# Attention scores scaled in the masking pass and kept in separate tiles, with the row maximum moved to a step of its own

### Which function is being tuned?

```python
# layer A, 12 heads of 32 channels
h = layernorm(x)
scores = q @ k.T * 384 ** -0.5 + 2 * adj            # q, k from h; per head
scores = where(any(scores != 0, axis=-1), scores, -inf)
x = x + (nan_to_num(softmax(scores)) @ v) @ Wo.T + bo

# layer B, 3 experts of 128 channels, causal
h = layernorm(x)
gate = softmax(relu(h @ Wg1 + bg1) @ Wg2 + bg2)     # top 2 of 3, softmax again -> w
q, k = h @ Wqk + bqk                                # the q of expert 0 gets a 3-tap convolution over tokens
y[e] = softmax(causal(q[e] @ k[e].T * 128 ** -0.5)) @ v[e]
x = x + (y * w) @ Wp + bp
```

### Which lines change?

- The custom pass of a score step of layer A now multiplies by `s_unit` as well, so that the scores leave it in natural units, and writes to one of three tiles `raw_score`, by c, in place of `S`. It frees the bank itself.
- The scaling of the minima (`sbias`) is gone: the exponential on ACT reads `raw_score`, takes `smin` as its bias and -1 as its scale, and writes `S`. It signals after every step, not once for three.
- The row maximum is a DVE step of its own, `A.smax.b.c`, placed later in DVE's list. A score step waits for the exponential and the row maximum of the same c of the graph before.
- The two layer norms on GpSimd negate the mean in an extra small operation and normalize with add and mult in place of subtract and mult. The adjacency is scaled with mult and mult by 1.0 in place of one mult.
- The second part of the gate leaves out one reduction and one subtraction (the exponential now takes the gates themselves), and the third part leaves out a copy.
- Semaphore increments that nothing waited for (`apart`) are gone, in all places.

The diff, cut to its core: the declarations of the small tiles, the other removals of `apart` and the handing over of names are left out.

```diff
@@ -104,13 +104,15 @@
         A.mix.3 B.mix.2 B.turn.3 B.mix.3
     """,
     "dve": """
-        A.score.0.0 A.score.0.1 A.v.0 A.score.0.2 A.v.1 B.hT.0 B.hT.1 B.hT.2 A.score.1.0 A.norm.0
-        A.ln1 A.v.2 A.v.3 A.score.1.1 B.conv B.v.0 A.score.1.2 A.score.2.0 B.v.1 B.v.2 A.score.2.1
-        B.v.3 A.mix.0 B.gate.0 A.norm.1 B.gate.1 A.score.2.2 A.proj.0 A.hT.0 A.hT.1 A.hT.2 B.score.0
-        B.gate.2 B.norm.0 B.score.1 A.qk.0 A.score.3.0 A.score.3.1 B.norm.1 A.qk.1 A.qk.2 A.norm.2
-        A.score.3.2 A.ln2.0 A.mix.1 A.qk.3 B.score.2 A.qk.4 A.qk.5 A.norm.3 B.norm.2 B.score.3
-        A.proj.1 B.mix.0 A.mix.2 A.ln2.1 B.norm.3 A.proj.2 A.mix.3 A.ln2.2 B.mix.1 B.proj.0 A.proj.3
-        A.ln2.3 B.mix.2 B.proj.1 B.mix.3 B.proj.2 B.proj.3
+        A.score.0.0 A.score.0.1 A.smax.0.0 A.v.0 A.score.0.2 A.smax.0.1 A.v.1 B.hT.0 B.hT.1
+        B.hT.2 A.score.1.0 A.smax.0.2 A.smax.1.0 A.norm.0 A.ln1 A.v.2 A.v.3 A.score.1.1 B.conv
+        B.v.0 A.score.1.2 A.smax.1.1 A.score.2.0 A.smax.1.2 B.v.1 B.v.2 A.score.2.1 A.smax.2.0
+        B.v.3 A.mix.0 B.gate.0 A.smax.2.1 A.norm.1 B.gate.1 A.score.2.2 A.proj.0 A.hT.0 A.hT.1
+        A.hT.2 B.score.0 B.gate.2 B.norm.0 B.score.1 A.qk.0 A.score.3.0 A.smax.2.2 A.score.3.1
+        A.smax.3.0 B.norm.1 A.qk.1 A.qk.2 A.smax.3.1 A.norm.2 A.score.3.2 A.ln2.0 A.mix.1 A.qk.3
+        B.score.2 A.qk.4 A.qk.5 A.smax.3.2 A.norm.3 B.norm.2 B.score.3 A.proj.1 B.mix.0 A.mix.2
+        A.ln2.1 B.norm.3 A.proj.2 A.mix.3 A.ln2.2 B.mix.1 B.proj.0 A.proj.3 A.ln2.3 B.mix.2
+        B.proj.1 B.mix.3 B.proj.2 B.proj.3
     """,
     "pool": """
         A.res A.norm.0 A.ln1 B.res A.norm.1 B.norm.0 B.norm.1 A.norm.2 A.ln2.0 A.norm.3 A.adj
@@ -133,7 +135,7 @@
 
 ORDER = {e: parse(text) for e, text in ORDER_OF_STEPS.items()}
 
-GATE_LINKS = 18
+GATE_LINKS = 17
 
 
 def evac_engine(step):
@@ -213,6 +214,7 @@
         Ks = sb("Ks", [STACK * HD, NH, GB * T], F16)
         V = sb("V", [P, GB, C])
         S = [sb(f"S{k}", [P, NH, T]) for k in range(2)]
+        raw_score = [sb(f"raw_score{k}", [P, HPC, T]) for k in range(KC)]
         PT = [sb(f"PT{k}", [P, HPC * T]) for k in range(KC)]
         oT_hi = [sb(f"oT_hi{k}", [P, KC, T], F32R) for k in range(2)]
         oT_lo = [sb(f"oT_lo{k}", [P, KC, T], F32R) for k in range(2)]
@@ -336,10 +338,6 @@
                     break
                 j -= RING[s]
             wait_evacuated(eng, r[j], following(g) if ahead(r[j]) else g)
-
-        def apart(eng):
-
-            eng.sem_inc(passed[eng.engine], 1)
 
         def following(g):
             return g + 1 if isinstance(g, int) else (g[0], g[1] + 1)
@@ -621,12 +619,12 @@
                 elif kind == "score" and A:
 
                     wait_evacuated(act, step, g)
-                    for h in range(c * HPC, (c + 1) * HPC):
-                        ins = nc.scalar.activation(S[b % 2][:, h, :], S[b % 2][:, h, :], ACT.Exp,
-                                                   bias=sbias[b % 2][:, h:h + 1], scale=s_unit_neg[:],
+                    for j in range(HPC):
+                        h = c * HPC + j
+                        ins = nc.scalar.activation(S[b % 2][:, h, :], raw_score[c][:, j, :], ACT.Exp,
+                                                   bias=smin[b % 2][:, h:h + 1], scale=-1.0,
                                                    accum_out=ssum[b % 2][:, h:h + 1])
-                    if c == KC - 1:
-                        ins.then_inc(exped, 1)
+                    ins.then_inc(exped, 1)
                 elif kind == "score":
                     wait_evacuated(act, step, g)
                     for e in range(NE):
@@ -645,8 +643,8 @@
                                          ACT.Copy).then_inc(hi_ready[stage], 1)
                 elif kind == "gate" and b < 2:
 
-                    act.wait_ge(gate_step, count(g, GATE_LINKS, (6, 11)[b]))
-                    nc.scalar.activation(g_tmp[(2, 5)[b]][:], g_tmp[(1, 4)[b]][:], ACT.Exp).then_inc(gate_exp, 1)
+                    act.wait_ge(gate_step, count(g, GATE_LINKS, (6, 9)[b]))
+                    nc.scalar.activation(g_tmp[(2, 4)[b]][:], g_tmp[(1, 3)[b]][:], ACT.Exp).then_inc(gate_exp, 1)
 
             groups(act, "act", do)
 
@@ -702,7 +700,6 @@
 
                     link_scale(nc.vector.tensor_tensor(s_kk[:], hinv[:, 0:1], hinv[:, 1:2], ALU.mult))
                     link_scale(nc.vector.tensor_scalar(s_unit[:], s_kk[:], A_SCALE / QK_SHIFT ** 2, None, ALU.mult))
-                    link_scale(nc.vector.tensor_scalar(s_unit_neg[:], s_unit[:], -1.0, None, ALU.mult))
                     link_scale(nc.vector.reciprocal(s_kk[:], s_unit[:]))
                     ins = nc.vector.tensor_scalar(adj_unit[:], s_kk[:], -2.0, None, ALU.mult)
                 else:
@@ -760,8 +756,8 @@
                 def each_e(col):
                     return col[:].unsqueeze(1).broadcast_to([P, NE, GB])
 
-                logit, shifted, e1, gates, d2, e2, above, lowest, sel = g_tmp
-                lmax, esum, einv, gmax, gmin, wsum, winv = g_col
+                logit, shifted, e1, gates, e2, lowest, sel = g_tmp
+                lmax, esum, einv, gmin, wsum, winv = g_col
                 v = nc.vector
                 if part == 0:
                     wait_evacuated(dve, ("B", "v", GB - 1, 0), g)
@@ -780,16 +776,12 @@
                     link(v.tensor_reduce(esum[:], over_e(e1), AXX, ALU.add))
                     link(v.reciprocal(einv[:], esum[:]))
                     link(v.tensor_tensor(gates[:], e1[:], each_e(einv), ALU.mult))
-                    v.tensor_reduce(gmin[:], over_e(gates), AXX, ALU.min)
-                    link(v.tensor_reduce(gmax[:], over_e(gates), AXX, ALU.max))
-                    v.tensor_tensor(d2[:], gates[:], each_e(gmax), ALU.subtract).then_inc(gate_step, 1)
-
-                    v.tensor_tensor(above[:], gates[:], each_e(gmin), ALU.not_equal)
+                    link(v.tensor_reduce(gmin[:], over_e(gates), AXX, ALU.min))
+                    v.tensor_tensor(sel[:], gates[:], each_e(gmin), ALU.not_equal)
                     v.tensor_tensor(lowest[:], gates[:], each_e(gmin), ALU.is_equal).then_inc(gate_step, 1)
                 else:
-                    dve.wait_ge(gate_step, count(g, GATE_LINKS, 12))
-                    v.tensor_copy(sel[:, 2, :], above[:, 2, :])
-                    link(v.tensor_tensor(sel[:, 0:2, :], above[:, 0:2, :], lowest[:, 1:3, :], ALU.max))
+                    dve.wait_ge(gate_step, count(g, GATE_LINKS, 11))
+                    link(v.tensor_tensor(sel[:, 0:2, :], sel[:, 0:2, :], lowest[:, 1:3, :], ALU.max))
                     link(v.tensor_tensor(sel[:, 0, :], sel[:, 0, :], lowest[:, 2, :], ALU.max))
                     dve.wait_ge(gate_exp, count(g, 2, 2))
                     link(v.tensor_tensor(gates[:], e2[:], sel[:], ALU.mult))
@@ -832,21 +824,21 @@
                     if b == 0 and c == 0:
                         dve.wait_ge(adj_scaled, count(g, 1, 1))
                     wait_products(dve, step, g)
-                    apart(dve)
+                    if not (static_zero(g) and b == 0):
+                        dve.wait_ge(exped, count(g, GB * KC, (b - 1) * KC + c + 1))
+                        dve.wait_ge(maxed, count(g, GB * KC, (b - 1) * KC + c + 1))
                     for j in range(HPC):
                         h = c * HPC + j
                         ins = nc.vector.tensor_tensor_reduce(
-                            S[b % 2][:, h, :], src[:, j * T:(j + 1) * T], adj2[:, b, :], 1.0, 3.0e38,
+                            raw_score[c][:, j, :], src[:, j * T:(j + 1) * T], adj2[:, b, :], s_unit[:], 3.0e38,
                             ALU.add, ALU.min, smin[b % 2][:, h:h + 1])
-                    ins.then_inc(biased, 1)
-                    dve.wait_ge(biased, count(g, GB * KC, b * KC + c + 1))
-
+                    ins.then_inc(freed, 1)
+                elif kind == "smax":
                     hs = slice(c * HPC, (c + 1) * HPC)
-                    nc.vector.tensor_scalar(sbias[b % 2][:, hs], smin[b % 2][:, hs], s_unit[:], None, ALU.mult)
-                    nc.vector.tensor_reduce(smax[b % 2][:, hs], S[b % 2][:, hs, :], AXX, ALU.max).then_inc(freed, 1)
+                    wait_evacuated(dve, ("A", "score", b, c), g)
+                    nc.vector.tensor_reduce(smax[b % 2][:, hs], raw_score[c][:], AXX, ALU.max).then_inc(maxed, 1)
                 elif kind == "score":
                     wait_products(dve, step, g)
-                    apart(dve)
                     for e in range(NE):
                         ins = nc.vector.tensor_tensor_reduce(
                             S2[b % 2][:, e, :], src[:, e * T:(e + 1) * T], later[:], 1.0, 3.0e38,
@@ -857,7 +849,8 @@
                     k = b % 2
                     nc.vector.tensor_scalar(live[k][:], smin[k][:], 0.0, None, ALU.not_equal).then_inc(guard, 1)
                     dve.wait_ge(guard, count(g, 2 * GB, 2 * b + 1))
-                    dve.wait_ge(exped, count(g, GB, b + 1))
```

(34 more changed lines are left out.)

### Where does the old version spend its time?

The page is one execution under the profiler, slowest core; times in us unless marked ns, Lnnn a source line. Parts: engine busy times, 40 slices in busy tenths (PEclk is TensorE's granted clock), DMA queues, the critical chain, the costliest instruction groups (busy, mean ns, idle before and its releaser), DMA issues.

```text
span 2403.7 us, 52336 instructions
## 1 busy us (share of the span) xinstructions
PE 2250.9 (94%) x16896; PEld 1603.9 (67%) x16896; DVE 1958.9 (81%) x7876; ACT 1636.6 (68%) x5290; POOL 1332.7 (55%) x1193
## 2 busy tenths in 40 slices
PE   2799999999999999999999999999999999999988
PEld 1566777666777666767666777667677667767666
DVE  4788878888888888888888888888888888878884
ACT  2676676676676776666776766776766766766863
POOL 1555664655655655655555655555656555646542
PEclk9899999999999999999999999999999999999999
DMA  5211222211222111222111222112222212222200
GB/s 150 58 51 39 67 71 71 52 51 41 71 71 71 48 48 48 71 72 71 48 42 53 71 71 71 45 41 58 71 71 60 54 40 62 71 71 58 54 18 27
DMA packets 142271, 143.25 MB, mean 60 GB/s; under 512 B 16816, under 2 KB 141360, under 8 KB 142000
## 3 DMA queue, kind: packets, MB, share of 16 engines
q1 hardware_dynamic: 142000, 139.91, 21.5%
HBM read 39.18 MB, written 25.17 MB: 27 GB/s over the span
## 4 chain that ended last, share of the span: by engine, by line
PE 64%; DVE 23%; SPq 4%; issue 4%; DMA 2%; ACT 1%; POOL 1%; DVEq 0%; POOLq 0%; ACTq 0%
PE B_bank L470 23%; PE A_bank L470 22%; PE A_bank L530 5%; DVE S L838 4%; SPq L441 4%; DVE smax L846 3%; PE B_bank L549 3%; PE A_bank L517 3%; DVE sbias L845 2%; PE A_bank L542 2%; DVE V L829 2%; DMA adj<-in_adj 2%; PE B_bank L524 2%; PE B_bank L496 2%; PE B_bank L534 2%
## 5 line engine op out<-in xcount | busy, mean ns | idle before, releaser
L625 ACT ACTIVATE S<-S,sbias,s_unit_neg 128x128 f32<-128x128 f32 x1536 | 736.5, 484 | 191.4 <-DVE smax L846 191.4
L977 POOL TENSOR_TENSOR S<-S,rowf 128x512 f32<-128x512 f32 x384 | 389.4, 1043 | 546.8 <-DVE rowf L865 546.8
L838 DVE CUSTOM_DVE_ANT_0 S<-A_bank,adj 128x128 f32<-128x128 f32 x1536 | 352.0, 284 | 18.6 <-PE A_bank L517 17.9
L982 POOL TENSOR_TENSOR S<-S,row2f 128x384 f32<-128x384 f32 x128 | 106.0, 828 | 353.3 <-DVE row2f L873 353.3
L625 ACT ACTIVATION_READ_ACCUMULATOR S<-S,sbias,s_unit_neg 128x1 f32 x1536 | 294.5, 192 | 0.0
L640 ACT ACTIVATE PT<-A_bank 128x512 f32<-128x512 f32 x384 | 217.3, 593 | 75.8 <-PE A_bank L530 75.8
L846 DVE TENSOR_REDUCE smax<-S 128x4 f32<-128x512 f32 x384 | 260.3, 678 | 0.0
L994 POOL TENSOR_SCALAR h<-x,mv,rstd 128x384 f32<-128x384 f32 x128 | 213.1, 1665 | 27.5 <-POOL rstd L990 27.5
L530 PE MATMUL A_bank<-ident,S 128*128 128x128 f32 x1536 | 217.2, 275 | 7.7 <-DVE V L829 4.5
L944 POOL TENSOR_SCALAR h<-xin,mv,rstd 128x384 f32<-128x384 f32 x126 | 213.2, 1704 | 13.7 <-issue 6.9
L530 PEld LDWEIGHTS A_bank<-ident,S 128*128 128x128 f32 x1536 | 182.7, 142 | 28.0 <-DVE V L829 4.7
(11 more groups left out here) (168 smaller groups left out, 6607.5 us busy)
## 6 DMA issues: line engine op xcount, KB each, us to landing
xin<-in_x SPq DMA_DIRECT2D x32, 768.0 KB, 4.6
Qs<-q_hi SPq DMA_DIRECT2D x256, 96.0 KB, 2.2
Ks<-k_hi SPq DMA_DIRECT2D x256, 96.0 KB, 2.6
out<-x1res SPq DMA_DIRECT2D x128, 192.0 KB, 1.9
Qs<-q_lo SPq DMA_DIRECT2D x128, 96.0 KB, 2.2
Ks<-k_lo SPq DMA_DIRECT2D x128, 96.0 KB, 2.2
adj<-in_adj SPq DMA_DIRECT2D x32, 256.0 KB, 3.5
S<-in_wq SPq DMA_DIRECT2D x1, 576.0 KB, 5.9
```

Of the source, the lines that this page charges most:

```text
L625: ins = nc.scalar.activation(S[b % 2][:, h, :], S[b % 2][:, h, :], ACT.Exp, bias=sbias[b % 2][:, h:h + 1], scale=s_unit_neg[:], accum_out= ...
L838: ins = nc.vector.tensor_tensor_reduce(S[b % 2][:, h, :], src[:, j * T:(j + 1) * T], adj2[:, b, :], 1.0, 3.0e38, ALU.add, ALU.min, smin[b ...
L977: nc.gpsimd.tensor_tensor(S[b % 2][:, hs, :], S[b % 2][:, hs, :], rowf[b % 2][:, hs].unsqueeze(2).broadcast_to([P, HPC, T]), ALU.mult).the ...
```

### How fast was the old version?

| | before |
|---|---|
| median of 3 timed runs | 2404.18 us (2404.14 to 2409.28) |
| the profiled execution: its own time, its span | 2405.69 us, 2403.7 us |
| PE busy | 2250.9 us (94%) |
| DVE busy | 1958.9 us (81%) |
| ACT busy | 1636.6 us (68%) |
| POOL busy | 1332.7 us (55%) |
| granted TensorE clock, mean | 0.99 |
| chain that ended last, by engine | PE 64%, DVE 23%, SPq 4%, issue 4% |

### Did it help?

The edit saved 3.6% of the run time.

| | before | after |
|---|---|---|
| median of the timed runs | 2405.81 us | 2319.45 us |
| range, number of runs | 2404.14 to 2409.28, 4 | 2315.92 to 2320.13, 4 |
| ratio, 95% interval | | 0.964, [0.9623, 0.9656] |
| span of the profiled execution | 2403.7 us | 2318.3 us |
| PE busy, PE idle (span less busy) | 2250.9, 152.8 us | 2238.4, 79.9 us |

A forecast was written before the change was run, and what follows sets the result against it. TensorE, busy 94% of the span, was taken as the bound, so only its idle time could be won: two waits closing, 47.6 + 29.4 = 77 us, less 10 us, gave 2404 - 67 = 2337 us, between 2315 and 2378.

The forecast's parts named there:

- both waits hang on VectorE's backlog: Layer B's first score step (0.95 us, through ScalarE) and layer A's third token transpose (1.59 us) wait on one DVE backlog.
- the relief of each path: Path to the bank: 3.1 us against a 1.59 us wait; path to the gate's first exponential: 1.6 plus 0.7 against 0.95.
- 3.1 us of relief: On the path to the bank: 1.6 us for the minima's scaling, 0.7 for the row maximum, 0.8 for the gate.
- 2.3: Path to the gate's first exponential: 1.6 us for the minima's scaling plus 0.7 for a maximum that moves behind it.
- The 0.8 us for the gate: The gate's second part loses two operations, probably with one stall of about 1 us: 0.8 us off the bank path.
- Nothing counted for GpSimd: GpSimd's add form may be quicker than subtract, but TensorE doesn't wait for its work in the steady state: no gain counted.
- Ten microseconds taken off: Waits opening elsewhere in the pass, as TensorE reaches all other steps 2.5 us earlier: 10 us off the gain.
- closing the two waits: TensorE's waits at the third transpose (47.6 us) and layer B's first score step (29.4 us) both close: 77 us.
- The rival in which score steps stand for exponentials: Score steps wait for the previous graph's exponential: 120 us cost, 2447 us in all; slower was given 0.06.

### Why was the forecast right in direction and short in size?

**The main cause of the 86 us.** TensorE set the pace and stood twice in each pass of 72 us behind VectorE's backlog. Ahead of the first score step of layer B it stood 0.95 us for ScalarE's last key evacuations, which came late because the gate's first exponential, ahead of them in ScalarE's list, waited for VectorE. Then it stood 1.59 us for a PSUM bank that VectorE frees, ahead of its third transpose of layer A's tokens. With the change these waits fell from 29.4 to 1.2 us and from 47.6 to 9.4 us, 66.4 us together. Another 6.1 us came from a wait for GpSimd's row scaling (9.2 to 3.1 us), and 12.5 us from TensorE's busy time (2250.9 to 2238.4 us). The sum is 85.0 us, of the 85.4 us by which the profiled span fell. Of the 12.5 us some 7 us (0.24 us in 30 passes) go with the first wait: with the exponential moved behind the key evacuations, and nothing else, a pass at full clock kept its 72.20 us but had 69.44 us busy in place of 69.68. Some 4 us go with GpSimd's part (2242.5 us busy when that is put back into the changed kernel). An ordinary pass at full clock went from 72.20 to 69.73 us:

```profile
924.85:997.05 72.20, 69.68 (x529) 49.80 (x530) 60.49 (x246) 50.72 (x166) 41.64 (x37) 1.00 0.22 59
...
1215.68:1287.90 72.22, 69.69 (x529) 49.81 (x530) 60.38 (x246) 50.72 (x166) 41.70 (x37) 1.00 0.22 59
```

```profile
1241.77:1311.50 69.73, 69.40 (x529) 49.83 (x530) 58.39 (x231) 46.61 (x166) 34.42 (x42) 1.00 0.23 62
```

These are passes before and a pass after: length, busy us of PE, weight load, DVE, ACT and POOL, granted clock, DMA. TensorE was idle for 2.5 us of a pass, and is for 0.3 us. Of the 29 passes looked at before, 12 were longer than that, 72.48 to 73.66 us and 8 us in all, at a clock of 1.00. All 29 looked at after took 69.71 to 69.74 us.

The pass gets shorter by as much as the third transpose starts earlier in it. Its start is read in one pass of each run, the times less are medians against the kernel before. The score part is all that the change does to the scores of layer A: scaled in the custom pass, written to tiles of their own, no scaling of the minima, the row maximum a step apart.

| what was changed | start of the transpose in the pass | earlier, times 30 | time less |
|---|---|---|---|
| nothing | 27.29 us | | |
| exponential behind the key evacuations | 27.29 us | 0 us | -18 us (the clock) |
| GpSimd's form alone | 27.31 us | 0 us | 6 us |
| shorter gate alone | 26.36 us | 28 us | 30 us |
| score part alone | 26.20 us | 33 us | 39 us |
| all but GpSimd's form | 25.28 us | 60 us | 66 us |
| all, the row maximum back in the score step | 25.18 us | 63 us | 79 us |
| all | 24.85 us | 73 us | 86 us |

**That both waits hang on VectorE's backlog, and the first through ScalarE: right, and shown.** With the exponential moved behind the key evacuations, in the kernel before, TensorE no longer waited at layer B's scores. With the score part alone, it did not either. ScalarE's attention exponentials got shorter with that part too, but before it ScalarE stood idle for 1.06 us ahead of the gate's first exponential, waiting for VectorE, so their length was not what held it.

**That the relief of each path is set against that path's own wait: wrong as reasoned, and harmless to the sum by luck.** The prediction set 3.1 us of relief on the path to the bank against a wait of 1.59 us. The waits stand in series. When the first closes, TensorE comes to the second by as much earlier, so the bank has to come at least 1.59 + 0.95 = 2.54 us earlier for both to go. The move of the exponential alone shows it: first wait gone, second up from 47.6 to 83.2 us, nothing won. The score part alone shows it too: it freed the bank 1.1 us earlier and closed the first wait, the second stayed at 46.9 us, and the kernel took 2368.55 us, 39 us less than before. The 3.1 us would have covered the 2.54 us as well, so what left part of the second wait is the size of the relief.

**The 3.1 us of relief: too much.** Measured on one pass, the third transpose's bank came 2.44 us earlier (27.29 to 24.85 us of the pass), and TensorE was ready for it 1.18 us earlier, so that 1.59 + 1.18 - 2.44 = 0.33 us of wait were left, 9.4 us in 30 passes. On the path to the gate's first exponential it was 1.49 us (21.84 to 20.35), where the prediction had 2.3. The prediction left out that the custom pass gets dearer by taking the scale as a pointer operand (284 to 345 ns, 0.24 us a score step), and that maxima which are put off land in the stretch that is late. With the row maximum put back into the score step, the kernel took 2329.39 us: taking it off the path to the bank is worth 10 us, half of what 0.68 us in 30 passes would be.

**The 0.8 us for the gate: right.** Two operations and one stall behind GpSimd leave the path. Alone, this part took the kernel to 2378.24 us, 30 us less, and the second wait from 47.6 to 19.6 us, 0.93 us a pass.

**Nothing counted for GpSimd: wrong, by up to 20 us, and this alone is the size of the miss of 18 us.** TensorE doesn't wait for the norms, but small operations of VectorE are held while a large GpSimd operation runs. GpSimd's faster form alone won 6 us, none of it in the two waits: the addition of the residual, 3.44 us long, came earlier and stalled an earlier scaling of the minima (`sbias`) for the same 1.6 us. Once that scaling is gone, the earlier addition meets nothing that it stalls; at its old place it stalls `g_hid`, the first small operation of the gate, by 0.4 us. With GpSimd's old form put back into the changed kernel the time was 2339.3 us, 20 us more than with the whole change. Of these, 9.6 us are in the wait for the bank, 2.9 us in the wait for the row scaling and 4.1 us in TensorE's busy time, 16.6 us together; the two profiled spans are 15.9 us apart. The Trainium skill, SBUF — State Buffer, section "Who interferes with whom", says that a `tensor_scalar` of VectorE can take the port pair that it shares with GpSimd, as an exclusive lock held for a whole instruction, and that a `tensor_reduce` never contends on trn2. The traces agree: the stalled `tensor_scalar` operations end within 0.1 us of the end of GpSimd's addition, while next to it, after the change, the maxima (`tensor_reduce`, 0.68 us) and the custom passes (0.35 us) take what they take elsewhere.

**Ten microseconds taken off for waits that would open elsewhere: wrong.** None opened. TensorE's busy time and the wait for the row scaling fell by 18.6 us in their place. In sum, closing the two waits was over-counted (77 against 66.4 us), and what lies outside them had the wrong sign (-10 against +18.6 us); that is how 67 us came to stand for 85. That the changed kernel without GpSimd's faster form, for which the forecast counted nothing, won 66 us and so nearly the 67 forecast is luck: its two waits gave 56.8 us and not 77, and what lies outside them gave 12 us and not -10.

**The three parts are not additive.** Alone the score part, the gate and GpSimd's form won 39, 30 and 6 us, 75 us in all, and together 86 us. The first two together won 66 us, against 69. The surplus is GpSimd's part, which pays in full only when what its operations would stall has gone.

**The rival in which score steps stand for exponentials:** it didn't come. After the change VectorE is idle for 32.7 us ahead of the custom passes of layer A, 32.4 us of it for TensorE's results.

### What carries over to other kernels?

When the pacing engine waits at several places in a pass for the same late engine, lay the passes side by side from a common instruction and compare when the resource comes with when the engine gets there; relief has to cover the sum of the waits, and closing the first of them alone wins nothing: a pass gets shorter by as much as the last of them ends earlier. A faster operation on an engine that nobody waits for can still pay; whether it does hangs on which small operations of a neighbouring engine fall beside its long ones. Work that is postponed off one path is worth its length only if it doesn't land in the stretch that was late.

### What did the runs show of the hardware?

- GpSimd's `tensor_scalar` on 128x384 took 1665 to 1730 ns in the mean as subtract and mult and 662 to 884 ns as add and mult, over all runs; on 128x512 it took 1574 ns as one mult and 693 ns as mult and mult by 1.0:

```profile
L925 POOL TENSOR_SCALAR adj<-adj,adj_unit 128x512 f32<-128x512 f32 x32 | 50.4, 1574 | 37.0 <-DMA adj<-in_adj 37.0
```

```profile
L916 POOL TENSOR_SCALAR adj<-adj,adj_unit 128x512 f32<-128x512 f32 x32 | 22.2, 693 | 19.9 <-DMA adj<-in_adj 18.7
```

- VectorE's custom pass on 128x128 took 61 ns more (284 to 345 ns) with a pointer operand in place of an immediate; it also writes another tile, and no run has the operand alone. One pointer operand less took 94 ns from ScalarE's exponential (484 to 390 ns), which no longer works in place either. The Trainium skill, ScalarE: Activation LUTs, section "What ACT_TABLE_LOAD costs", gives about 93 ns for each such operand, and the trace agrees.
- With the exponential moved behind the key evacuations TensorE stood 2.76 us at one place in a pass. Behind it the granted clock was 0.53 to 0.62 in one pass looked at closely and 1.00 in the next, and 13 of 30 such passes had a mean clock of 0.98 and took 1.7 us more. In the kernel before, with 0.94 and 1.59 us of idle time 2.2 us of work apart, the mean clock was 1.00 in each of the 29 passes looked at.
- A small operation of VectorE was held until a running GpSimd operation ended: the scaling of 128x4 minima took 1.58 us (0.23 us elsewhere) beside an addition of 128x1536, and `tensor_tensor` operations on 128x12 took 0.69 to 1.01 us (0.16 us elsewhere) beside row scalings of 1.04 us. A `tensor_reduce` on 128x12 beside the same row scalings took 0.17 us.
